# Self-attention weights split tile by tile inside the cross loop, and normalisation moved to ScalarE

**Profiler page.** How to read it: one execution, slowest core, us unless ns; L and a number is a source line. 1 busy time by engine, 2 the same in 40 slices (tenths; PEclk the granted TensorE clock), 3 DMA queues, 4 the chain that set the end, 5 groups by cost and what they waited for, 6 DMA issues and landing times. The chain is left out here.

```text
span 1196.8 us, 26898 instructions
## 1 busy us (share of the span) xinstructions
PE 1054.1 (88%) x9028; PEld 886.1 (74%) x9028; DVE 735.2 (61%) x2057; ACT 504.2 (42%) x1289; POOL 475.8 (40%) x640
## 2 busy tenths in 40 slices
PE   2369999999999999589999999976679999999980
PEld 2359999999998999468888888866666666666650
DVE  7957878888888888645455554556853333333326
ACT  1345665665665666333333332322104444444430
POOL 4535555555555554142001010000026666676630
PEclk9789999999999999689999999995559999999995
DMA  7112221222221221200000000009613333333328
GB/s 222 52 32 47 54 55 45 54 55 52 48 54 49 50 55 25 66 19 1 1 2 1 1 0 1 1 1 381 261 37 98 99 101 101 100 100 100 102 62 348
DMA packets 78832, 87.74 MB, mean 73 GB/s; under 512 B 42544, under 2 KB 68592, under 8 KB 78128
## 3 DMA queue, kind: packets, MB, share of 16 engines
q1 hardware_dynamic: 68816, 59.83, 16.1%
q0 software_dynamic: 9120, 26.47, 7.5%
q10 hardware_dynamic: 832, 0.59, 0.3%
HBM read 69.89 MB, written 16.97 MB: 73 GB/s over the span
## 5 line engine op out<-in xcount | busy, mean ns | idle before, releaser
L1745 PE MATMUL ps<-wgu,xT_e 128*128 x380 | 160.3, 545 | 0.3 <-issue 0.3
L647 ACT ACTIVATE probs<-ps,nmax 128x257 f32<-128x257 f32 x256 | 120.1, 483 | 64.6 <-DVE nmax L707 64.6
L1706 DVE COPY aT<-ps 128x256 f32<-128x256 f32 x95 | 40.3, 424 | 163.5 <-PE ps L1754 163.5
L1647 POOL DMA_INDIRECT xg<-token_rows,from_row x95 | 92.2, 971 | 107.1 <-issue 82.7
L590 POOL TENSOR_TENSOR cl<-craw,ch 128x514 fp32r<-128x514 f32 x64 | 76.4, 1193 | 134.3 <-ACT ch L637 134.3
L1652 POOL DMA_INDIRECT pair_rows<-y,to_row x95 | 93.7, 986 | 60.5 <-ACT y L1680 58.4
L1745 PEld LDWEIGHTS ps<-wgu,xT_e 128*128 128x128 f32 x380 | 72.8, 192 | 41.2 <-issue 36.5
L1763 PE MATMUL ps<-wd,aT 128*128 x380 | 97.9, 381 | 0.4 <-ACT y L1680 0.4
L697 DVE SCALAR_TENSOR_TENSOR kl<-ps,bk,kh 128x258 fp32r<-128x258 f32 x128 | 56.4, 482 | 58.2 <-ACT kh L642 58.2
L707 DVE TENSOR_REDUCE nmax<-ps 128x2 f32<-128x514 f32 x128 | 83.3, 674 | 0.2 <-PE ps L849 0.2
L831 PE MATMUL ps<-ch,wkv_h 128*128 128x258 f32 x256 | 77.5, 303 | 5.4 <-POOL cl L590 5.3
(11 more groups left out here) (269 smaller groups left out, 2914.8 us busy)
## 6 DMA issues: line engine op xcount, KB each, us to landing
craw<-in_ctxT SPq DMA_DIRECT2D x64, 257.0 KB, 2.8
wgu<-in_eGU SPq DMA_DIRECT2D x4, 2560.0 KB, 16.7
wgu<-pair_rows SPq DMA_DIRECT2D x4, 2048.0 KB, 15.1
wd<-in_eWd SPq DMA_DIRECT2D x1, 6144.0 KB, 34.1
vl<-vlast_scratch SPq DMA_DIRECT2D x128, 32.0 KB, 2.6
sraw<-in_sWqkv SPq DMA_DIRECT2D x4, 768.0 KB, 6.6
resid<-in_x SPq DMA_DIRECT2D x4, 512.0 KB, 9.7
self_wraw<-in_sWo SPq DMA_DIRECT2D x2, 1024.0 KB, 8.8
```

The costliest lines, as they stand in the source:

```text
L647: act.activation(probs[:, r, 0:NK], ps[:, r, 0:NK], ACT.Exp, bias=nmax[:, u, r:r + 1], accum_out=rsum[:, u, r:r + 1]).then_inc(exp_done, 1)
L1647: nc.gpsimd.indirect_dma_start(out=xg[b][:, :], out_offset=None, in_=rows, in_offset=bass.IndirectOffsetOnAxis(ap=from_row[:, i:i + 1], ax ...
L1745: last = nc.tensor.matmul(ps[:, i % 2, 0:2 * UW], xT[:, i % NW, c * P:(c + 1) * P], wgu[:, bass.ds(at + c * 2 * CW, 2 * UW)], start=c == 0 ...
```

**Timings so far.**

| What | us |
|---|---|
| median of 3 runs (1198.42 to 1200.17) | 1199.62 |
| profiled execution's own time | 1198.54 |
| its span | 1196.8 |
| query phase: last eviction of it on VectorE ends at | 72.9 |
| cross loop: TensorE's `attend` and `scores` run from about 80 to about | 490 |
| busy over the whole span: TensorE / VectorE / ScalarE / GpSimd | 1054.1 / 735.2 / 504.2 / 475.8 |

**Task.**

```python
# x: (64, 32, 256), ctx: (64, 257, 256), f32
h = layernorm(x)
q = qdq(h) @ qdq(wq).T + bq                # qdq: symmetric int8 rounding, one scale a row
k, v = split(ctx @ wkv.T + bkv)
o = softmax(q k^T / 4) v                   # cross attention, 16 heads of 16, 64 batches
x = x + qdq(o) @ qdq(wp).T + bp
x = x + self_attention(layernorm(x))       # weights Wq, Wk, Wv: 256 x (2048 + 512 + 512), then Wo
x = x + experts(layernorm(x))              # top 4 of 32, and small shared ones
```

**Change tried.** Four things. The split of the self-attention weights leaves the query phase: it is done 192 columns at a time, once a tile, in the second batch of each turn of the cross loop, through one raw buffer that SyncE reloads at the end of the turn. The high part of the cross weights is copied by ScalarE in place of GpSimd. The normalisation of the queries' input is done by ScalarE as `x * rstd + (-mean * rstd)`, for which VectorE computes `minus_mean` (`root`), in a second buffer of `xn`. The orders of work of ScalarE and VectorE in the query phase are rearranged for it.

```diff
@@ CrossFirst.prepare
-        pool.wait_ge(self.w_loaded, 16)
-        nc.gpsimd.tensor_tensor(hi, self.wraw[:, :, :], self.ones[:, :].unsqueeze(2).broadcast_to([P, DC, 2 * D]),
-                                ALU.mult).then_inc(self.w_hi, 1)
         pool.wait_ge(self.w_hi, 1)
         nc.gpsimd.tensor_tensor(self.wkv_l[:, :, :], self.wraw[:, :, :], f32(hi), ALU.subtract).then_inc(self.w_split, 1)
@@ SelfWeights
-    CHUNK = COLS // 4
+    CHUNK = COLS // NT
+    def load(self, sp, raw, cols):
+        sp.dma_start(raw[:, :, :], self.t["sWqkv"][:, cols].rearrange("(c p) n -> p c n", p=P)).then_inc(self.loaded, 16)
+    def split(self, pool, raw, ones, n):
+        hi, lo = (w[:, :, bass.ds(n * self.CHUNK, self.CHUNK)] for w in self.parts)
+        pool.wait_ge(self.loaded, n * 16 + 16)
+        self.nc.gpsimd.tensor_tensor(hi, raw[:, :, :], ones[:, :].unsqueeze(2).broadcast_to([P, DC, self.CHUNK]),
+                                     ALU.mult).then_inc(self.hi_done, 1)
+        pool.wait_ge(self.hi_done, n + 1)
+        self.nc.gpsimd.tensor_tensor(lo, raw[:, :, :], f32(hi), ALU.subtract).then_inc(self.split_done, 1)
@@ phase_queries
             first.load(sp)
-            self_w.load(sp, sraw)
             first.prepare(pool)
-            self_w.split(pool, sraw, first.ones)
# ScalarE
+            def normal(g):
+                act.wait_ge(root_ready, g + 1)
+                for j in range(GT):
+                    n = g * GT + j
+                    last = act.activation(xn[:, g % 2, j, :], X[:, n, :], ACT.Identity, bias=minus_mean[:, n:n + 1], scale=rstd[:, n:n + 1])
+                last.then_inc(xn_ready, 1)
             weight_hi(0)
             deviations(0)
+            normal(0)
+            act.wait_ge(first.w_loaded, 16)
+            act.activation(first.wkv_h[:, :, :], first.wraw[:, :, :], ACT.Copy).then_inc(first.w_hi, 1)
+            deviations(1)
             round_ints(0)
-            deviations(1)
+            normal(1)
             copy_ints(0)
             round_ints(1)
             deviations(2)
             for g in range(NG):
+                if g + 2 < NG:
+                    normal(g + 2)
                 if g + 1 < NG:
                     copy_ints(g + 1)
                 queries_hi(g)
# VectorE
-                steps.then(normalise(nc, X, mv, rstd, xn, g))
+                nc.vector.scalar_tensor_tensor(out=minus_mean[:, tiles], in0=mv[:, tiles, 0], scalar=-1.0, in1=rstd[:, tiles],
+                                               op0=ALU.mult, op1=ALU.mult).then_inc(root_ready, 1)
             weight(0)
             statistics(0)
+            root(0)
+            statistics(1)
             scales(0)
-            statistics(1)
+            root(1)
             weight_lo(0)
             clip(0)
             scales(1)
             statistics(2)
+            root(2)
@@ phase_cross, SyncE
+            self_w.load(sp, sraw, slice(0, self_w.CHUNK))
             with sp.Fori(0, NT - 1) as it:
...
+                sp.wait_ge(self_w.split_done, it + 1)
+                self_w.load(sp, sraw, bass.ds(it * self_w.CHUNK + self_w.CHUNK, self_w.CHUNK))
@@ phase_cross, GpSimd, one(it, b, ...)
+                if b == 1:
+                    self_w.split(pool, sraw, first.ones, it)
                 if more >= 1:
                     last_key(n + 1, (b + 1) % BT, it + (b + 1) // BT + 1)
```

More of the change, by code:

```diff
@@ L104, in program @@
                 phase_queries(nc, t, X, wpT_h, wpT_l, ident, mv, rstd, ps, qT, vlast_dram, first, self_w)
-                phase_cross(nc, t, X, wpT_h, wpT_l, mv, ps, qT, ident, vlast_dram, first)
+                phase_cross(nc, t, X, wpT_h, wpT_l, mv, ps, qT, ident, vlast_dram, first, self_w)
             phase_self(nc, t, X, ident, mv, rstd, ps, self_w)
@@ L219, in __init__ @@
         self.parts = [ctx.enter_context(nc.sbuf_tensor(f"sWqkv_{x}", [P, DC, self.COLS], F32R)) for x in ("hi", "lo")]
-        self.loaded = [ctx.enter_context(nc.semaphore(f"sw_loaded{n}")) for n in range(2)]
-        self.hi_done, self.split_done = (ctx.enter_context(nc.semaphore(n)) for n in ("sw_hi", "sw_split"))
+        self.loaded, self.hi_done, self.split_done = (ctx.enter_context(nc.semaphore(n)) for n in ("sw_loaded", "sw_hi", "sw_split"))
         self.W = {"q": [w[:, :, 0:SH * SD] for w in self.parts], "k": [w[:, :, SH * SD:(SH + KV) * SD] for w in self.parts],
                   "v": [w[:, :, (SH + KV) * SD:] for w in self.parts]}
[L225 to L240, removed]
+    def load(self, sp, raw, cols):
[7 more added lines that the diff above has]
+        self.nc.gpsimd.tensor_tensor(lo, raw[:, :, :], f32(hi), ALU.subtract).then_inc(self.split_done, 1)
 def phase_queries(nc, t, X, wpT_h, wpT_l, ident, mv, rstd, ps, qT, vlast_dram, first, self_w):
@@ L260, in phase_queries @@
         wdeq = sb("wdeq", [P, 2, DC, D])
-        sraw = sb("sraw", [P, 2, DC, self_w.CHUNK])
         wqT_h = sb("wqT_h", [P, DC, D], F32R)
@@ L271, in phase_queries @@
         std = sb("std", [P, NT])
-        xn = sb("xn", [P, GT, D])
+        xn = sb("xn", [P, 2, GT, D])
+        minus_mean = sb("minus_mean", [P, NT])
         amax = sb("amax", [P, NT])
@@ L287, in phase_queries @@
         var_ready, std_ready = sem("var_ready"), sem("std_ready")
+        root_ready, xn_ready = sem("root_ready"), sem("xn_ready")
         scales_ready, rounded_ready = sem("scales_ready"), sem("rounded_ready")
@@ L345, in round_ints @@
                     n = g * GT + j
-                    last = act.activation(rounded[:, j, :], xn[:, j, :], ACT.Identity, bias=shift[:, 0:1], scale=rs[:, n:n + 1])
+                    last = act.activation(rounded[:, j, :], xn[:, g % 2, j, :], ACT.Identity, bias=shift[:, 0:1], scale=rs[:, n:n + 1])
                 last.then_inc(rounded_ready, 1)
@@ L403, in statistics, with root @@
                 nc.vector.tensor_scalar(rstd[:, tiles], mv[:, tiles, 1], EPS, None, ALU.add).then_inc(var_ready, 1)
-            def scales(g):
+            def root(g):
                 tiles = slice(g * GT, (g + 1) * GT)
@@ L408, in scales @@
                 steps.then(nc.vector.reciprocal(rstd[:, tiles], std[:, tiles]))
-                steps.then(normalise(nc, X, mv, rstd, xn, g))
-                row_scales(nc, steps, xn[:, :, :], amax[:, tiles], sx[:, tiles], rs[:, tiles]).then_inc(scales_ready, 1)
+                nc.vector.scalar_tensor_tensor(out=minus_mean[:, tiles], in0=mv[:, tiles, 0], scalar=-1.0, in1=rstd[:, tiles],
+                                               op0=ALU.mult, op1=ALU.mult).then_inc(root_ready, 1)
+            def scales(g):
+                tiles = slice(g * GT, (g + 1) * GT)
+                dve.wait_ge(xn_ready, g + 1)
+                row_scales(nc, steps, xn[:, g % 2], amax[:, tiles], sx[:, tiles], rs[:, tiles]).then_inc(scales_ready, 1)
             def clip(g):
@@ L445, in _ @@
                     statistics(g + 3)
+                    root(g + 3)
                 if g == 2:
@@ L495, with phase_cross @@
 THREE = ((0, 0), (0, 1), (1, 0))
-def phase_cross(nc, t, X, wpT_h, wpT_l, mv, ps, qT, ident, vlast_dram, first):
+def phase_cross(nc, t, X, wpT_h, wpT_l, mv, ps, qT, ident, vlast_dram, first, self_w):
     HH = XH // 4
@@ L525, in phase_cross @@
         rounded = sb("rounded_o", [P, D])
+        sraw = sb("sraw", [P, DC, self_w.CHUNK])
         ints, intsT = sb("ints_o", [P, D]), sb("intsT_o", [P, DC, P], F32R)
```

**After the run.** The edit saved 1.4% of the run time.

The changed kernel takes 1181.26 us in the median (1181.09 to 1185.19) where the kernel before takes 1199.76 (1198.42 to 1200.17). The medians are 18.5 us apart; the ratio over the runs is 0.9856, 95% interval 0.9834 to 0.9877, which is 17 us or 1.4% faster.

| Stretch | before, us | after, us | difference |
|---|---|---|---|
| query phase, to the end of its last VectorE operation | 72.90 | 56.94 | -15.96 |
| from there through the cross loop, to its last write of `mv` | 424.84 | 423.68 | -1.16 |
| the rest of the span | 699.06 | 698.98 | -0.08 |

The account below looks back on a forecast made before the run. VectorE, waiting beside GpSimd's splits, was taken to pace the query phase, and TensorE the cross loop. 1199.6 less 17 us in the query phase plus 1.5 allowed in the cross loop gave about 1184 us, between 1179 and 1190.

Parts of the forecast that it names:

- normalisations of 7.04 and 10.87 us: Query phase: two groups' normalisations under GpSimd's long self-attention splits, 1.38 us with GpSimd idle; 15.2 us are VectorE waiting.
- 5 us of further waits: Query phase: a clip and some small VectorE operations in the same stretch are stretched too, by some 5 us in all.
- The later first rounding: Query phase: ScalarE copies the cross weights' high part and normalises before its first rounding, putting that some 3 us later.
- The new pace: Query phase after the change: round trip of projection, q, transpose, next projection sets the pace, 7.0 us a group.
- both sides: Query phase: the splits leave the phase and the normalisation leaves VectorE, 1.38 us a group, four groups.
- 1 to 2 us of loss: Cross loop: allowance over 16 tiles for VectorE operations stretched beside the added GpSimd work and late weights of the last key.
- The way to the other side: Cross loop: split delays the last key's product; 1.7 us reaching TensorE in all 16 tiles loses 27 us; slower: 0.04.

**Why the prediction was right.**

**The main cause.** The kernel is faster because VectorE no longer waits, in the query phase, for GpSimd's instructions on the self-attention weights. With the split alone moved into the cross loop, the kernel took 1183.36 us against 1198.77 for the kernel before, and the query phase ended at 56.88 us where it had ended at 72.90; with the whole change it ends at 56.94.

**The waits were read rightly as waits.** The prediction took the normalisations of 7.04 and 10.87 us, against 1.38 undisturbed, as waits beside GpSimd. A normalising instruction of 0.41 us took 2.84 and 3.63 us, and both times ended 0.16 us after the GpSimd instruction in progress. When the same split was done in instructions on a quarter of the columns each, with the same loads, the two normalisations took 2.64 and 3.95 us and the kernel 1191.72: what one wait costs is set by the length of GpSimd's instruction.

**Its 5 us of further waits were in part not the change's to remove.** It counted 15 us in the normalisations and some 5 in a clip and small operations. Of these 5, the clip (2.43 us for 0.68) and an `rstd` (1.65 for 0.17) were held under GpSimd's split of the cross weights, which stays. Only the row scales `sx` (1.34 for 0.17) and an `rstd` (1.55 for 0.17) were held under the self-attention weights, 2.6 us together. So the split that was moved had held VectorE for 17.7 us, not 20, and moving it alone gave back 16.0. In that kernel VectorE waits 1.3 us for ScalarE and TensorE ahead of q of group 0, where it had not waited.

**The later first rounding cost nothing.** The prediction put ScalarE's first rounding some 3 us later, behind the normalisation and the copy. It came 2.3 us later (17.57 against 15.25 us), but the clip behind it ended at 21.29 us, no later than before (21.55), since there the clip had been held under the cross weights' split.

**The new pace had the right size and a wrong path.** The prediction said that q of group 0 would start near 29 us and that of group 3 near 50, that the phase would end near 56, and that the pace would be the round trip of projection, q, transpose and next projection at 7.0 us a group. The times came at 28.4, 50.5 and 56.9 us, and groups 1 to 3 took 6.9 us each; the phase gave 16.0 us where 17 were forecast. But none of these three q waited for its projection. The changed kernel around q of group 2:

```profile
40.48 1.03 ACT L329 ACTIVATE qT_hi<-ps 128x1024 fp32r<-128x1024 f32 x1 [0.59 <-PE ps L145]
41.40 2.06 ACT L335 ACTIVATE rounded<-xn,shift,rs 128x256 f32<-128x256 f32 x4
42.86 0.28 PE L153 MATMUL ps<-wqT_l,intsT 128*128 128x256 f32 x1
43.50 0.69 DVE L120 TENSOR_SCALAR ints<-rounded 128x1024 f32<-128x1024 f32 x1 [0.73 <-ACT rounded L335]
44.11 1.65 DVE L442 SCALAR_TENSOR_TENSOR q<-ps,sx,bq_b 128x256 f32<-128x256 f32 x4
```

The projection's last product ends at 43.14 us. q stands behind the next group's clip on VectorE, the clip waits for ScalarE's rounding, and the rounding stands behind the copy of the transposed q of group 1. The projections of groups 1 and 3 were over 3.5 and 1.8 us before their q began, and VectorE worked without a gap from the clip at 43.50 to the end of the last q. So the pace is VectorE's own work and its waits for ScalarE. The 7.0 us came out because they were read from rows of the kernel before, which hold VectorE's own work and one wait for ScalarE too; the named path did not set them.

**One step gave credit to a part that brings nothing here.** The prediction said that the change removes both sides, the splits and the normalisation on VectorE, and left their shares open. They do not add: the move of the split alone ends the phase 16.0 us earlier, the rest of the change alone 8.0 us (72.90 to 64.92, kernel 1192.26 us), both together 16.0. Without the long splits, 1.38 us a group taken from VectorE are worth nothing: one normalisation of 1.38 us fell between the starts of q of groups 1 and 3, and without it VectorE waits 2.4 us there for ScalarE, where it had waited 1.0. With the splits in place, even operations on four elements a partition took 1.4 to 2.2 us.

**The cross loop cost less than allowed.** The prediction allowed 1 to 2 us of loss for VectorE operations held up there and for late weights of the last key. The split of 2.03 us fits into GpSimd's idle time: 14 turns of the loop take 356.70 us against 356.28, 0.4 us more, and the write of `resid` takes 283 ns. That the margin is thin was seen when the split's work was doubled: the kernel took 1186.11 us, a turn 0.20 us more, because that write then took 496 ns.

**That the loop came out 1.2 us shorter is not the change's doing as far as the runs show.** With the split alone moved, the loop took 425.1 us, against 424.8 before and 423.7 with the whole change. In the changed kernel's profiled execution 0.7 us less than before lie ahead of the first write of `mv`, a finished tile's row statistics, and 0.85 behind the last but one, and at both ends TensorE's granted clock was higher (1.00 against 0.64 from 6 to 8 us behind the end of the query phase, 0.83 against 0.50 in the first three us of the last tile). What moved the clock there is open. The forecast of 1184 us lay 2.7 above the profiled execution's 1181.4. The loop took 2.7 us less than allowed, 1.6 of them by this luck; the profiled execution before was 1.1 under the median that the sum began with; and the phase gave 1 us less than forecast, the other way.

**The way to the other side did not occur.** All 1.7 us of the split reaching TensorE in every tile would have given 1210 us. The last key's product does start 1.9 us later in its batch, but nothing waited for it: VectorE adds it some 4 us after it is done, and before its exponentials ScalarE waits for VectorE's row maxima alone.

**What to carry to other kernels.**

When a VectorE operation on SBUF takes several times its usual duration, compare its end with the end of the GpSimd instruction beside it before counting its work: what VectorE loses is about the number of such meetings times the rest of a GpSimd instruction, so even a four-element operation on the critical chain pays. Moving GpSimd's work that nobody needs yet to a stage where it idles recovered nearly all of it here (16.0 of 17.7 us); shorter GpSimd instructions in place recover part (about half here), and moving the large VectorE operations elsewhere leaves the small ones waiting. Before filling the idle time of such a stage, look at which VectorE operations the shifted GpSimd instructions will then meet. And for each hold, name the GpSimd instruction that it lies under: those under work that stays, here the cross weights', are not won.

**What the runs showed of the hardware.**

Which VectorE operations are held could be read off one phase. Held under GpSimd: `tensor_scalar` from SBUF to SBUF in all three sizes that occur (4, 256 and 1024 elements a partition; at 4, up to 1.75 us, usually 0.17), and `scalar_tensor_tensor` with both inputs in SBUF (2.17 to 2.21 us, usually 0.16). Not held in the same stretch: `tensor_reduce` (1.22 us throughout), `bn_stats` (1.4 us for four), `reciprocal` (0.18), and the evictions from PSUM (1.65 us for four). The Trainium skill, "SBUF — State Buffer", section "Who interferes with whom", states this division for a second SBUF input, for `tensor_scalar` and for `tensor_reduce`, and the traces agree.

The hold works the other way too, in the kernel before, where the clip started first and GpSimd's multiplication took 3.27 us, 2.79 elsewhere:

```profile
34.76 0.68 DVE L120 TENSOR_SCALAR ints<-rounded 128x1024 f32<-128x1024 f32 x1
34.77 3.27 POOL L237 TENSOR_TENSOR sWqkv_hi<-sraw,ones_cross 128x1536 fp32r<-128x1536 f32 x1
```

TensorE's clock at the start of the cross loop differs between kernels whose instructions there are the same. Windows of the kernel before and then of the changed one, the first 6 us from the end of the query phase and the 2 us behind them (window: its length, busy us of PE, PEld, DVE, ACT, POOL, granted clock, DMA share, GB/s):

```profile
72.90:78.90 6.00, 3.60 (x17) 3.63 (x18) 0.62 (x3) 2.25 (x5) 5.09 (x12) 0.50 0.22 35
78.90:80.90 2.00, 2.00 (x13) 1.87 (x14) 0.57 (x2) 1.13 (x1) 0.71 (x2) 0.64 0.55 117
```

```profile
56.90:62.90 6.00, 3.57 (x17) 3.60 (x18) 0.62 (x3) 2.22 (x5) 5.06 (x12) 0.52 0.22 36
62.90:64.90 2.00, 2.00 (x22) 1.73 (x21) 1.33 (x3) 1.17 (x1) 0.77 (x2) 1.00 0.61 130
```

In the first window both are at the lower level (1.2 GHz; 0.50 and 0.52 of full speed); in the second the changed kernel is at 2.4 GHz throughout and has issued 22 matmuls where the kernel before has 13. Over all six traced kernels this second window had 0.50 to 1.00, and the first row maxima came 7.6 to 8.7 us after the phase's end. In the last tile, from the last but one write of `mv` to the last, the changed kernel takes 10.15 us with a clock of 0.83 in the first three, the kernel before 11.00 with 0.50, and the other four 10.66 to 11.30 with 0.50 to 0.55. So up to two us of a kernel's time turn here on its two ends, where the clock rises and falls, which no part of the change aims at.
